# Three expert feed-forward blocks by sorted tiles of rows in place of all rows through all experts

## The chip, the cores and the metric

The kernel runs on one core of a Trainium2 chip. The metric is device time in microseconds (us) of one execution of the whole program. Five engines work side by side, each with its own queue of instructions and with semaphores between them: TensorE (PE) multiplies, VectorE (DVE) and ScalarE (ACT) work on elements, GpSimd (POOL) does small arithmetic and can issue DMAs with a list of row numbers, and SyncE (SP) issues DMAs.

## The reference

A decoder of twelve blocks runs over 16 batches of 256 rows with 128 columns, all in fp32. Three of the blocks are mixtures of experts, and only they are changed.

```python
# L0_ffn (E=16 experts, K=4 chosen, hidden 128); x is 16 x 256 rows of 128 in all
xn = xf * rsqrt(mean(xf * xf) + EPS) * norm_scale
logits = xn @ wg + bg
vals, idx = top_k(logits, K);  gates = softmax(vals)
h = einsum('th,ehd->etd', xn, w1) + b1          # every row through every expert
s = a * sigmoid(ALPHA * a) * (b + 1.0)          # a, b: even and odd columns of h, clipped
y = einsum('eti,eih->eth', s, w2) + b2
t = einsum('eth,te->th', y, gate_full)          # gate_full is zero for 12 of the 16 experts
# L1_ffn: E=8, K=2, hidden 256, silu(p1) * p2, plus the mean of S=2 shared experts
# L2_ffn: 4 usable experts, K=2, hidden 704, silu(p1) * p3, no biases
# the decoder: x = x + block(layernorm(x)) for
#   L0_attn, L0_xattn, L0_ffn, L1_attn, L1_xattn, L1_ffn, L2_attn, L2_xattn, L2_ffn, L3_attn, L3_xattn, L3_ffn
```

For each row only K experts have a gate that isn't zero, so a row needs 4 of 16, 2 of 8 and 2 of 4 experts.

## The kernel before

Everything is one unrolled program. A unit is one batch (256 rows, two halves t of 128) of one stage; the stages are a0, x0, f0, a1, x1, f1, o, a2, f2, a3, a4, f3 (L102): a is attention, x cross attention, o the attention with offsets, f a feed-forward block. `STREAMS` = 4 lanes each take every fourth unit, stage after stage, and a planner (`Plan`, L265) merges the steps of the four lanes (`steps_of`, L141) into one order with the spans of L189 to L226. Every engine runs its part of that order strictly, so an engine's queue is this list, and an instruction that waits holds up all behind it. Lanes go from one stage to the next without meeting: while one lane is in the last unit of a stage, another is in the first of the next.

In f0, f1 and f2 all experts run for all rows. A chunk is 128 columns of the hidden layer of an expert: f0 has 16 chunks per batch, f1 has 20 (16 of the routed experts, 4 of the two shared ones), f2 has 22, so 256, 320 and 352 chunks in all. `hidden` (L948 and L950) multiplies the transposed rows `xnT` by the two first matrices, 128x256 each; DVE, ACT (and in f0 POOL, L1841) make the hidden chunk from the bank; `down` (L967) multiplies it by the third, two halves of 128x128, and sums an expert's chunks in a bank. `add_output` (L1685) multiplies the sum by the gate of the row and adds it to x, two instructions per expert and batch. The gates come from `route_choice`, `route_weights` and `route_gates`. The weights of a stage's experts lie in SBUF, loaded as one group by ACT's queue a stage ahead. Rows and results don't leave SBUF in these blocks, and SP has nothing to issue there.

POOL computes the inverse root of each unit's variance (L1826 to L1831, 13 small instructions), and DVE's `xn` (L1348) waits for it. SP issues the DMAs of the attention stages (L1909 to L1934), which put q and k in place for the heads.

## Time and profile before

| | us |
|---|---|
| median of 3 runs | 4171.18 (4169.86 to 4171.28) |
| the profiled execution | 4173.23 |
| its span in the trace | 4171.4 |
| PE busy | 3472.2 (83%) |
| DVE busy | 2871.5 (69%) |
| ACT busy | 1567.4 (38%) |
| POOL busy | 836.3 (20%) |

The page has one row for each engine with its busy time, then the span in 40 slices of 104 us, each a digit of busy tenths, and under them the TensorE clock that was granted (9 is 90% or more of 2.4 GHz, 5 is 1.2 GHz). The chain that ended last follows the end of the program back to what released each step. The queries of the trace give the same for any stretch, line or engine.

### The profile page before, as it was taken

The page shows a single profiled execution, that of the slowest core. Times are in us where ns is not written, and L with a number is a line of the kernel's source. Part 1 is how long each engine was busy: PE and PEld are TensorE (multiplying, and loading weights), DVE is VectorE, ACT ScalarE, POOL GpSimd, SP SyncE. Part 2 cuts the span into 40 slices and gives each one's busy share as a digit, 9 for nine tenths or more (in the row PEclk, how much of TensorE's full clock was granted, in tenths as well). Part 3 has the DMA queues.
Part 4 walks back from the last instruction along what each step waited for, and adds up shares of the span by engine and source line. Part 5 has one row for each costly group of instructions (what it writes and reads, how often), then busy time and mean ns, then how long its engine had stood idle before and what let it go on. Part 6 is the DMA issues. An engine that isn't in the chain of part 4 may idle for free.

```text
span 4171.4 us, 77110 instructions
## 1 busy us (share of the span) xinstructions
PE 3472.2 (83%) x27060; PEld 2580.5 (62%) x27060; DVE 2871.5 (69%) x8713; ACT 1567.4 (38%) x3422; POOL 836.3 (20%) x2836
## 2 busy tenths in 40 slices
PE   3666678888788789999999999976799998897667
PEld 1333467767444678888666666654688886454346
DVE  4776478888678456666888888856444445886566
ACT  1555554554355224444211111124433333453443
POOL 2111256676111220000001000011100000111123
PEclk8998579999899679999999999988899999998889
DMA  3111000000221000000010000011000001211110
GB/s 115 45 43 26 1 1 12 1 1 11 79 52 44 1 1 9 1 1 1 1 43 1 1 1 1 8 31 44 15 1 1 1 1 32 51 48 38 44 39 20
DMA packets 163957, 90.56 MB, mean 22 GB/s; under 512 B 48662, under 2 KB 160278, under 8 KB 162934
## 3 DMA queue, kind: packets, MB, share of 16 engines
q1 hardware_dynamic: 162570, 70.97, 6.9%
q10 hardware_dynamic: 1008, 14.65, 0.9%
q8 instruction: 223, 3.65, 0.4%
q14 instruction: 156, 1.28, 0.1%
HBM read 27.97 MB, written 2.30 MB: 7 GB/s over the span
## 4 chain that ended last, share of the span: by engine, by line
PE 49%; DVE 26%; issue 7%; POOL 6%; ACT 6%; SPq 4%; DMA 2%; DVEq 0%; ACTq 0%; POOLq 0%
PE banks L967 10%; PE banks L948 8%; PE banks L950 8%; SPq L1918 3%; DVE negm L1439 3%; PE banks L1064 3%; ACT work L1094 2%; PE banks L849 2%; POOL work L1841 2%; DVE negm L1436 2%; ACT work L1131 2%; PE banks L1052 2%; PE banks L825 1%; DVE k_stack L1788 1%; PE banks L662 1%
## 5 line engine op out<-in xcount | busy, mean ns | idle before, releaser
L967 PEld LDWEIGHTS banks<-weights,work 128*128 128x128 f32 (+1 forms) x4096 | 599.0, 196 | 109.8 <-DVE work L1664 36.8
L967 PE MATMUL banks<-weights,work 128*128 128x128 f32 (+1 forms) x4096 | 630.9, 284 | 28.3 <-ACT work L1200 21.9
L948 PE MATMUL banks<-xnT,weights 128*128 128x256 f32 x1984 | 616.0, 395 | 24.8 <-ACT work L1200 21.1
L1826 POOL TENSOR_SCALAR rstd<-var 128x2 int32<-128x2 int32 (+1 forms) x192 | 38.0, 198 | 2967.3 <-DVE var L1336 2965.2
L1131 ACT ACTIVATE work<-banks 128x384 f32<-128x384 f32 (+1 forms) x896 | 426.1, 536 | 371.0 <-PE banks L754 120.6
L950 PE MATMUL banks<-xnT,weights 128*128 128x256 f32 x1856 | 563.6, 386 | 0.0
L1094 ACT ACTIVATE work<-banks 128x512 f32<-128x512 f32 (+3 forms) x432 | 219.5, 515 | 634.7 <-PE banks L1019 412.7
L950 PEld LDWEIGHTS banks<-xnT,weights 128*128 128x128 f32 x1856 | 360.7, 194 | 51.3
L948 PEld LDWEIGHTS banks<-xnT,weights 128*128 128x128 f32 x1984 | 321.1, 196 | 49.1 <-ACT work L1200 24.2
L1685 DVE SCALAR_TENSOR_TENSOR x<-banks,gates,x 128x128 f32<-128x128 f32 x960 | 287.9, 344 | 57.9 <-PE banks L967 46.3
L1841 POOL TENSOR_SCALAR work<-work 128x256 f32<-128x256 f32 x256 | 293.0, 1144 | 141.7 <-ACT work L1198 128.4
L1674 DVE SCALAR_TENSOR_TENSOR work<-banks,work 128x256 f32<-128x256 f32 x352 | 144.8, 423 | 225.7 <-ACT work L1204 157.6
L1439 DVE TENSOR_REDUCE negm<-banks 128x2 f32<-128x512 f32 (+1 forms) x384 | 241.2, 683 | 68.9 <-PE banks L730 68.2
L1204 ACT ACTIVATE work<-banks 128x256 f32<-128x256 f32 x352 | 133.5, 384 | 322.9 <-PE banks L950 315.7
L1204 ACT ACTIVATE work<-banks,weights 128x256 f32<-128x256 f32 x320 | 148.5, 474 | 250.6 <-PE banks L950 232.1
L662 PE MATMUL banks<-weights,xn 128*128 128x128 f32 x384 | 93.9, 334 | 145.4 <-DVE xn L1348 143.3
L1198 ACT ACTIVATE work<-banks,f_b3p 128x256 f32<-128x256 f32 x256 | 121.0, 473 | 243.4 <-DVE work L1655 243.2
L1436 DVE TENSOR_REDUCE negm<-banks 128x1 f32<-128x256 f32 x512 | 211.5, 413 | 0.0
L1674 DVE SCALAR_TENSOR_TENSOR work<-banks,weights,work 128x256 f32<-128x256 f32 x320 | 148.9, 479 | 67.1 <-ACT work L1204 65.9
L1348 DVE TENSOR_SCALAR xn<-x,mv,rstd 128x128 f32<-128x128 f32 x384 | 116.3, 345 | 113.2 <-POOL rstd L1831 112.6
L1435 DVE TENSOR_REDUCE negm<-banks 128x1 f32<-128x128 f32 x512 | 144.7, 283 | 65.7 <-PE banks L719 64.4
L1052 PE MATMUL banks<-work,spread 64*128 64x256 f32 x1216 | 182.4, 404 | 0.0
(256 smaller groups left out, 6510.0 us busy)
## 6 DMA issues: line engine op xcount, KB each, us to landing
q_stack<-work SPq DMA_DIRECT2D x480, 64.0 KB, 2.0
k_stack<-work SPq DMA_DIRECT2D x288, 64.0 KB, 2.0
q_stack<-in_rows_q SPq DMA_DIRECT2D x100, 64.0 KB, 2.2
weights<-in_packed ACTq DMA_DIRECT2D x1, 4226.0 KB, 13.7
weights<-in_packed ACTq DMA_DIRECT2D x1, 3932.0 KB, 14.2
weights<-in_packed ACTq DMA_DIRECT2D x1, 3168.5 KB, 13.5
k_stack<-work SPq DMA_DIRECT2D x192, 16.0 KB, 1.8
q_stack<-negmT SPq DMA_DIRECT2D x160, 12.0 KB
```

What stands on the lines that cost most here:

```text
L948: mm = pe.matmul(ps[:, 0:SEQ], w(f"{f}_w1")[:, c * P:(c + 1) * P], xnT[:, lane, :], start=True, stop=True)
L950: mm = pe.matmul(ps[:, SEQ:2 * SEQ], w(f"{f}_w3")[:, c * P:(c + 1) * P], xnT[:, lane, :], start=True, stop=True)
L967: mm = pe.matmul(banks_t[:, acc, t * P:(t + 1) * P], hid[p0:p1, lane, chunk % 3, t * P:(t + 1) * P], w(f"{f}_w2")[p0:p1, chunk * P:(chunk ...
L1052: mm = pe.matmul(ps[:, u * SEQ:(u + 1) * SEQ], spread[rows, 2 * (k % 2) + u, :], PT[rows, lane, c, :], start=True, stop=True)
L1094: act.activation(dst, src, ACT.Copy, **kw).then_inc(done.s, 1)
L1131: act.activation(probs[:, lane, c % PROB_SLOTS, odd, 0:width], ps[:, 0:width], ACT.Exp, scale=HD ** -0.5 if s == "a3" else 1.0).then_inc(p ...
L1204: act.activation(sg[:, lane, c % 2, :], ps[:, 0:SEQ], ACT.Silu, bias=bias).then_inc(sg_ready.s, 1)
L1436: ins = dve.tensor_reduce(negm[:, lane, 1, heads], ps[:, P:3 * P], AX.X, ALU.max, negate=True)
L1439: ins = dve.tensor_reduce(negm[:, lane, :, heads], v, AX.X, ALU.max, negate=True)
L1674: dve.scalar_tensor_tensor(out=hid[:, lane, c % 3, :], in0=ps[:, SEQ:2 * SEQ], scalar=bias, in1=sg[:, lane, c % 2, :], op0=ALU.add, op1=AL ...
L1685: ins = dve.scalar_tensor_tensor(out=xt, in0=banks_t[:, banks.at("y", f, b, e)[0], t * P:(t + 1) * P], scalar=gates[:, lane * TT + t, e:e ...
L1841: pool.tensor_scalar(ub[:, lane, c % 2, :], ub[:, lane, c % 2, :], -6.0, 8.0, ALU.max, ALU.min).then_inc(u_ready.s, 1)
```

## The change

For each of f0, f1 and f2 the rows are sorted by expert through DRAM. The stage list grows by g, t and c for each block, and the order is cut into runs (`RUNS_OF`): (x0, f0), g0, t0, (c0, a1), (x1, f1), g1, t1, (c1, o), (a2, f2), g2, t2, (c2, a3). In a run of two stages a lane does both for its batch, then takes its next batch.

- f: norm, logits, `choose` (top K on DVE, gates), `place` (PE counts with `earlier` and `ones` how many rows of each expert come before, DVE turns that into row numbers `slots`), then POOL writes the 128 rows of each half once for each chosen expert to `rows_in` by indirect DMA, 2 x K DMAs per batch. f1 keeps its two shared experts as 4 chunks in this stage. The norm of the lane's next unit waits until these DMAs have read `xn`.
- g: after the last `place`, DVE makes `table`: which expert and which 256 rows each tile takes. SP puts zeros behind each expert's rows (1 + E DMAs, 17, 9 and 5), each with a number that it reads from `pad_row`.
- t: the number of tiles is fixed at the most that there can be, 79, 39 and 35. Each tile has 1, 2 or 6 chunks. SP reads the tile's row from `table` (a TENSOR_LOAD and three register instructions), loads 128 KB of rows, reads `table` again, loads the tile's weights (192 KB, 384 KB, 1088 KB), and stores 128 KB of results. PE transposes the rows first. A tile has one `down` chunk of lag in place of three.
- c: POOL fetches the K results of each row, 2 x K indirect DMAs per batch, and `combine` on DVE adds them to x with the gates.

The steps in `needs` wait for all units of the step named: no table before the last `place`, no rows before the table, no gather before the last tile. The experts' weights are copied once within DRAM into one block for each expert (`set_experts`, on ACT's queue: f0 at the start, f1 and f2 in a1). Groups of weights in SBUF shrink to what isn't routed. Chunks before and after: 256, 320, 352 against 79, 78 + 64, 210.

```diff
+REGION = (B + 1) * SEQ
+TILES = {f: (B * SEQ * k + e * (SEQ - 1)) // SEQ for f, (e, k) in EXPERTS.items()}
+PARTS_AT = {"t0": (0, P, 2 * P), "t1": (0, 2 * P, 4 * P), "t2": (0, HID2, 2 * HID2)}
+CHUNKS = {"t0": 1, "t1": 2, "t2": -(-HID2 // P), "f1": 2 * S1, "f3": CH3}
+DOWN_LAG = {"t0": 1, "t1": 1, "t2": 1, "f1": 3, "f3": 3}
+WIDTH = {t: PARTS_AT[t][2] + CHUNKS[t] * P for t in PARTS_AT}
+
+AHEAD = {"t0": 8, "t1": 8, "t2": 4}
+TILE_COLS = max(AHEAD[t] * WIDTH[t] for t in WIDTH)
+
...
+RUNS_OF = [("a0",), ("x0", "f0"), ("g0",), ("t0",), ("c0", "a1"), ("x1", "f1"), ("g1",), ("t1",), ("c1", "o"), ("a2", "f2"),
+           ("g2",), ("t2",), ("c2", "a3"), ("a4",), ("f3",)]
...
+        biased = [("biased", s, b)] * (s != "f2")
+        chunks = [("chunk", s, b, c) for c in range(CHUNKS[s] + DOWN_LAG[s])] if s in CHUNKS else []
+        return (norm + [("logits", s, b), ("choose", s, b), ("place", s, b)] + chunks[:2] + biased + chunks[2:]
+                + ([("emit", s, b)] if chunks else []))
+    if s[0] == "g":
+        return [("table", s, b)]
+    if s[0] == "t":
+        n, ahead = count_of(s), AHEAD[s]
+        first = [("rows", s, b)] + [("weights", s, j) for j in range(b, ahead, STREAMS)] if b < STREAMS else []
+        return (first + [("turn_rows", s, b)] + [("rows", s, j) for j in (b + STREAMS,) if j < n]
+                + [("chunk", s, b, c) for c in range(CHUNKS[s] + DOWN_LAG[s])] + [("emit", s, b)]
+                + [("weights", s, j) for j in (b + ahead,) if j < n])
+    if s[0] == "c":
+        return [("gather", s, b), ("combine", s, b)]
+    return norm + [("logits", s, b)] + [("chunk", s, b, c) for c in range(CHUNKS[s] + DOWN_LAG[s] + 1)] + [("select", s, b)]
+
...
+def needs(v):
+
+    step, s, *_ = v
+    return {"table": ("place", FFN_OF.get(s)), "rows": ("table", "g" + str(s)[1:]), "weights": ("table", "g" + str(s)[1:]),
+            "gather": ("emit", "t" + str(s)[1:])}.get(step)
...
+                if left.get(needs(v)):
+                    continue
...
+            def turn_rows(t, j):
+                lane = stream_of(t, j)
+                _, ps, full = take(banks, ("rows", t, j), xnT_ready, t, j)
+                pe.wait_ge(rows_loaded[lane].s, rows_loaded[lane].at(t, j))
+                for i in range(TT):
+                    mm = pe.transpose(ps[:, i * P:(i + 1) * P], xn[:, lane, i, :], ident)
+                mm.then_inc(full, 1)
...
+            def place(f, b):
+                lane = stream_of(f, b)
+                e = EXPERTS[f][0]
+                _, ps, full = take(banks, ("counts", f, b), counted, f, b)
+                pe.wait_ge(hot_ready.s, hot_ready.at(f, b))
+
+                first, second = (em[:, lane * TT + t, 0:e] for t in range(TT))
+                pe.matmul(ps[:, 0:e], earlier[:, :], first, start=True, stop=True)
+                pe.matmul(ps[:, e:2 * e], earlier[:, :], second, start=True, stop=False)
+                pe.matmul(ps[:, e:2 * e], ones[:, :], first, start=False, stop=True)
+                pe.matmul(ps[:, 2 * e:3 * e], ones[:, :], first, start=True, stop=False)
+                pe.matmul(ps[:, 2 * e:3 * e], ones[:, :], second, start=False, stop=True).then_inc(full, 1)
+                if f != "f2":
+                    output_biases(f, b)
 
...
+                ahead = plan.ahead_of.get((s, b), "  ")
+                if ahead[0] in EXPERTS:
+                    after(scattered[lane], *ahead)
...
+            def place(f, b):
+
+                lane = stream_of(f, b)
+                mine = slice(lane * TT, (lane + 1) * TT)
+                e, k = EXPERTS[f]
+                ps = see(banks, "counts", f, b)
+                start = base[:, int(f[1]), 0:e]
+                order = [key[1] for step, *key in plan.steps if step == "place" and key[0] == f]
+                if b != order[0]:
+                    after(counted, f, order[order.index(b) - 1])
+                link(dve.tensor_tensor(lg[:, mine, 0:e], ps[:, 0:TT * e].rearrange("p (t e) -> p t e", t=TT),
+                                       start.unsqueeze(1).to_broadcast([P, TT, e]), ALU.add))
+                dve.tensor_tensor(start, start, ps[:, TT * e:(TT + 1) * e], ALU.add).then_inc(counted.s, 1)
+                each = picked[:, lane, :, 0:k, 0:e]
+                link(dve.tensor_tensor(each, hot[:, lane, :, 0:k, 0:e],
+                                       lg[:, mine, 0:e].unsqueeze(2).to_broadcast([P, TT, k, e]), ALU.mult))
+                link(dve.tensor_reduce(topf[:, mine, 0:k], each, AX.X, ALU.add))
+                dve.tensor_copy(slots[:, b, :, 0:k], topf[:, mine, 0:k]).then_inc(slots_ready.s, 1)
...
+            def make_table(g, _):
+
+                f = FFN_OF[g]
+                e, n = EXPERTS[f][0], TILES[f]
+                last = [key for step, *key in plan.steps if step == "place" and key[0] == f][-1]
+                after(counted, *last)
+                start = base[:, int(f[1]), 0:e]
+                dve.tensor_copy(pad_row[:, 0:e], start).then_inc(pads_ready.s, 1)
+                a, z = per_expert[:, 0, 0, 0:e], per_expert[:, 0, 1, 0:e]
+                link(dve.scalar_tensor_tensor(out=a, in0=w("sixteen")[:, 0:e], scalar=-float(REGION), in1=start,
+                                              op0=ALU.mult, op1=ALU.add))
...
+                dve.tensor_scalar(table[:, 1, 0:n], kept, float(P), None, ALU.mult)
+                link(dve.scalar_tensor_tensor(out=row, in0=expert, scalar=float(REGION // SEQ), in1=row, op0=ALU.mult, op1=ALU.add))
+
+                dve.tensor_scalar(table[:, 0, 0:n], row, float(SEQ), None, ALU.mult).then_inc(table_ready.s, 1)
+                after(table_ready, g, 0)
+                if f != "f2":
+                    biases_of_tiles(f, passed, other, kept)
...
+                if b >= STREAMS:
+                    after(stored[lane], f, b - STREAMS)
+                dve.tensor_copy(ybuf[:, lane, :, :].rearrange("p t d -> p (t d)"), ps).then_inc(emitted.s, 1)
+
+            def combine(c, b):
+                lane = stream_of(c, b)
+                after(fetched[lane], c, b)
+                n = EXPERTS[FFN_OF[c]][1]
+                for k in range(n):
+                    for t in range(TT):
+                        xt = x[:, b, t, :]
+                        ins = dve.scalar_tensor_tensor(out=xt, in0=gathered[:, lane, t, k, :], scalar=chosen_gate[:, b, t, k:k + 1],
+                                                       in1=xt, op0=ALU.mult, op1=ALU.add)
+                    if k < n - 1:
+                        link(ins)
+                ins.then_inc(combined.s, 1)
+                after(combined, c, b)
...
+            def rows_to_experts(f, b):
+                lane = stream_of(f, b)
+                after(slots_ready, f, b)
+                for t in range(TT):
+                    for k in range(EXPERTS[f][1]):
+                        pool.indirect_dma_start(rows_in[f], bass.IndirectOffsetOnAxis(slots[:, b, t, k:k + 1], 0),
+                                                xn[:, lane, t, :], None).then_inc(scattered[lane].s, 16)
...
+            def rows_from_experts(c, b):
+                lane = stream_of(c, b)
+                f = FFN_OF[c]
+                if b < STREAMS:
+                    after(places_ready, "g" + f[1], 0)
+                    for ring in stored:
+                        pool.wait_ge(ring.s, max(v for k, v in ring.values.items() if k[0] == "t" + f[1]))
+                else:
+                    after(out_taken, *plan.ahead_of[c, b])
+                for t in range(TT):
+                    for k in range(EXPERTS[f][1]):
+                        pool.indirect_dma_start(gathered[:, lane, t, k, :], None, rows_out[f],
+                                                bass.IndirectOffsetOnAxis(slots[:, b, t, k:k + 1], 0)).then_inc(fetched[lane].s, 16)
...
+            def set_pads(g, _):
+
+                f = FFN_OF[g]
+                zeros = kpad[:, 0:TT, 0:P]
+                n = EXPERTS[f][0]
+                sp.dma_start(rows_in[f][n * REGION:, :].rearrange("(t p) d -> p t d", p=P),
+                             kpad[:, 0, 0:P].unsqueeze(1).to_broadcast([P, TT * n, P])).then_inc(pads_set.s, 16)
+                after(pads_ready, g, 0)
+                for e in range(n):
+                    at = sp.value_load(pad_row[0:1, e:e + 1], min_val=e * REGION, max_val=e * REGION + B * SEQ)
+                    sp.dma_start(rows_in[f][bass.ds(at, SEQ), :].rearrange("(t p) d -> p t d", p=P), zeros).then_inc(pads_set.s, 16)
+                after(table_ready, g, 0)
+                sp.wait_ge(experts_set[f], 16 * len(runs_of_experts(f)))
+
+            def tile_rows(t, j):
+
+                f = FFN_OF[t]
+                at = sp.value_load(table[0:1, 0, j:j + 1], min_val=0, max_val=EXPERTS[f][0] * (REGION + SEQ) - SEQ)
+                return rows_in[f][bass.ds(at, SEQ), :].rearrange("(t p) d -> p t d", p=P)
+
+            def load_rows(t, j):
+                lane = stream_of(t, j)
+                if j < STREAMS:
+                    f, g = FFN_OF[t], "g" + t[1]
+                    after(pads_set, g, 0)
+                    for ring in scattered:
+                        sp.wait_ge(ring.s, max(v for k, v in ring.values.items() if k[0] == f))
+                else:
+                    slot, n = banks.at("rows", t, j - STREAMS)
+                    sp.wait_ge(banks.full[slot], n)
+                sp.dma_start(xn[:, lane, :, :], tile_rows(t, j)).then_inc(rows_loaded[lane].s, 16)
+
+            def load_weights(t, j):
+                f, ring = FFN_OF[t], weights_loaded[j % AHEAD[t]]
+                if j >= AHEAD[t]:
+                    after(hid_used, t, j - AHEAD[t], CHUNKS[t] - 1)
+                at = sp.value_load(table[0:1, 1, j:j + 1], min_val=0, max_val=(EXPERTS[f][0] - 1) * P)
+                sp.dma_start(tile_weights(t, j), experts[f][bass.ds(at, P), :]).then_inc(ring.s, 16)
+
+            def store_rows(t, j):
+                if t in TILES_OF:
+                    lane = stream_of(t, j)
+                    after(emitted, t, j)
+                    to = rows_out[TILES_OF[t]][j * SEQ:(j + 1) * SEQ, :].rearrange("(t p) d -> p t d", p=P)
+                    sp.dma_start(to, ybuf[:, lane, :, :]).then_inc(stored[lane].s, 16)
+
             def store(f, b):
                 if f == "f3":
                     after(x_final, f, b)
...
+            def set_experts(f):
+                if f in sparse:
+                    for to, source in runs_of_experts(f):
+                        act.dma_start(to, source).then_inc(experts_set[f], 16)
...
-            def add_output(f, b, e):
-                lane = stream_of(f, b)
-
-                after(hid_used, f, b, ENDS[f, e], e)
-                if e:
-                    after(y_added, f, b, e - 1)
-                for t in range(TT):
-                    xt = x[:, b, t, :]
-                    ins = dve.scalar_tensor_tensor(out=xt, in0=banks_t[:, banks.at("y", f, b, e)[0], t * P:(t + 1) * P],
-                                                   scalar=gates[:, lane * TT + t, e:e + 1], in1=xt, op0=ALU.mult, op1=ALU.add)
-                ins.then_inc(y_added.s, 1)
...
```

The names in the orders below: `rstd` and `newton` are the inverse root, `work` is the shared scratch of the lanes, `rows_f` is `rows_in`, `out_f` is `rows_out`, `experts_f` the sorted weights.

POOL in f0, where its work before is the second half of the chunks (L1841) between two inverse roots:

```order
L1841 TENSOR_SCALAR work<-work 128x256 [waits u_in] x16
L1826 TENSOR_SCALAR rstd<-var 128x4 [waits variance_ready]
L1828 TENSOR_TENSOR newton<-rstd 128x4 [waits pool_done]
L1829 TENSOR_TENSOR newton<-newton,var 128x4 [waits pool_done]
L1830 TENSOR_SCALAR newton<-newton 128x4 [waits pool_done]
L1831 TENSOR_TENSOR rstd<-rstd,newton 128x4 [waits pool_done]
```

POOL in the same place of the changed kernel, in the run (x0, f0):

```order
L2116 DMA rows_f<-xn,slots 73728x128 [waits slots_ready]
L2116 DMA rows_f<-xn,slots 73728x128 x7
L2093 TENSOR_SCALAR rstd<-var 128x2 [waits variance_ready]
L2095 TENSOR_TENSOR newton<-rstd 128x2 [waits pool_done]
L2096 TENSOR_TENSOR newton<-newton,var 128x2 [waits pool_done]
L2097 TENSOR_SCALAR newton<-newton 128x2 [waits pool_done]
L2098 TENSOR_TENSOR rstd<-rstd,newton 128x2 [waits pool_done]
```

Eight indirect DMAs now stand between two inverse roots of each batch and the two of the next, and the inverse roots of all four lanes stand behind them.

SP before, between the last stores of a0 and the first of a1, which is all that it has around f0:

```order
L1934 DMA q_stack<-negmT 3x8x256 [waits negmT_ready]
L1934 DMA q_stack<-negmT 3x8x256
L1909 DMA q_stack<-in_rows_q 16x2048 [waits part0]
L1912 DMA k_stack<-image_k 16x2048
L1914 DMA q_stack<-in_rows_q 16x2048
L1914 DMA k_stack<-in_rows_q 16x2048
```

SP in the middle of t0 of the changed kernel:

```order
L2271 DMA out_f<-work 128x2x128 [waits emitted]
L2263 TENSOR_LOAD table [waits hid_used]
L2263 ISA x2
L2264 ISA
L2264 DMA weights<-experts_f 128x384
L2271 DMA out_f<-work 128x2x128 [waits emitted] x2
L2244 TENSOR_LOAD table [waits bank_full2]
L2244 ISA x2
L2257 ISA
L2257 DMA xn<-rows_f 128x2x128
```

Between the attention stages SP now has three DMAs and two look-ups for every tile, 79 times in t0, with the stores' wait for the end of a tile (`emitted`) ahead of the next tile's loads.

## Rows read from the trace of the kernel before

**Rows 1.** The page: busy time and share of each engine, and the granted clock.
```profile
PE 3472.2 (83%) x27060; PEld 2580.5 (62%) x27060; DVE 2871.5 (69%) x8713; ACT 1567.4 (38%) x3422; POOL 836.3 (20%) x2836
PEclk8998579999899679999999999988899999998889
```

**Rows 2.** The chain of work that ended last, by engine and by line.
```profile
PE 49%; DVE 26%; issue 7%; POOL 6%; ACT 6%; SPq 4%; DMA 2%; DVEq 0%; ACTq 0%; POOLq 0%
```

**Rows 3.** Busy time of each engine by stretch (x: instructions), one for each stage.
```profile
core 0: us, PE busy (x) PEld busy (x) DVE busy (x) ACT busy (x) POOL busy (x), PEclk, DMA share, GB/s
...
410.00:555.00 145.00, 93.76 (x397) 66.99 (x397) 74.04 (x317) 70.14 (x145) 40.72 (x208) 0.54 0.00 1
555.00:1050.00 495.00, 409.88 (x2236) 353.93 (x2235) 421.58 (x1456) 249.36 (x590) 337.29 (x463) 0.94 0.02 5
1050.00:1370.00 320.00, 264.79 (x3377) 144.01 (x3375) 237.76 (x879) 151.00 (x355) 44.83 (x223) 0.94 0.21 57
1370.00:1530.00 160.00, 124.77 (x623) 108.52 (x618) 74.68 (x299) 32.73 (x122) 40.64 (x195) 0.64 0.00 1
1530.00:2010.00 480.00, 467.11 (x2886) 420.80 (x2886) 311.69 (x1070) 207.25 (x408) 42.46 (x208) 0.99 0.01 3
2010.00:2720.00 710.00, 682.00 (x4515) 483.43 (x4514) 616.87 (x1035) 103.33 (x191) 69.21 (x208) 0.99 0.03 9
2720.00:2955.00 235.00, 157.85 (x1665) 104.82 (x1666) 138.88 (x430) 75.88 (x157) 38.35 (x195) 0.84 0.16 37
2955.00:3503.00 548.00, 533.01 (x3198) 461.90 (x3197) 246.04 (x897) 199.32 (x439) 42.25 (x217) 0.97 0.01 3
3503.00:3800.00 297.00, 257.55 (x3171) 146.45 (x3170) 249.68 (x879) 140.81 (x324) 39.52 (x200) 0.96 0.20 50
```

**Rows 4.** The same by stretches of 100 us: f1, f2 and a1 in their middle.
```profile
1600.00:1700.00 100.00, 97.78 (x605) 89.10 (x605) 63.92 (x222) 43.05 (x85) 7.61 (x39) 1.00 0.03 9
3200.00:3300.00 100.00, 100.00 (x597) 88.02 (x596) 47.00 (x174) 35.79 (x82) 7.61 (x39) 1.00 0.00 1
1200.00:1300.00 100.00, 88.04 (x1188) 47.10 (x1186) 82.18 (x305) 52.50 (x123) 12.90 (x66) 1.00 0.20 51
```

**Rows 5.** The chain in order of time in x0: start, length, what.
```profile
487.41 0.96 PE banks L861 x2
...
495.17 0.96 PE banks L861 x2
...
502.94 0.96 PE banks L861 x2
```

**Rows 6.** Groups of instructions: busy us, mean ns of one, idle before them.
```profile
L1685 DVE SCALAR_TENSOR_TENSOR x<-banks,gates,x 128x128 f32<-128x128 f32 x960 | 287.9, 344 | 57.9 <-PE banks L967 46.3 <-DVE x L1685 8.4
L1828 POOL TENSOR_TENSOR newton<-rstd 128x2 f32<-128x2 f32 (+1 forms) x576 | 130.5, 227 | 46.0
L1841 POOL TENSOR_SCALAR work<-work 128x256 f32<-128x256 f32 x256 | 293.0, 1144 | 141.7 <-ACT work L1198 128.4
```

**Rows 7.** The same, DVE in f0 alone: the routing's instructions.
```profile
L1592 DVE TENSOR_REDUCE em<-work 128x32 f32<-128x128 f32 x16 | 5.9, 370 | 0.6
L1602 DVE RECIPROCAL rsum<-rsum 128x2 f32<-128x2 f32 x16 | 2.7, 166 | 0.5
```

**Rows 8.** SP in order of time: start, time that the issue took, DMAs.
```profile
0.73 1.97 SPq L1871 DMA_DIRECT2D x<-in_x  x4
...
210.11 1.87 SPq L1918 DMA_DIRECT2D q_stack<-work  x3
```

**Rows 9.** ACT's DMA issues at the start, in the same view.
```profile
4.99 0.86 ACTq L1240 DMA_DIRECT2D weights<-in_packed  x2
```

**Rows 10.** DMA issues: count, KB each, median us from issue to landing.
```profile
q_stack<-work SPq DMA_DIRECT2D x480, 64.0 KB, 2.0
...
weights<-in_packed ACTq DMA_DIRECT2D x1, 4226.0 KB, 13.7
```

**Rows 11.** DMA queue: packets, MB, share of 16 engines over the span.
```profile
q1 hardware_dynamic: 162570, 70.97, 6.9%
```

536 lines of the change are left out of this document (340 added, 196 removed).

## The prediction

> **What bounds the kernel now.** I read the page first. TensorE is busy 83% of the span and DVE 69% [rows 1], and the chain that ended last lies 49% on PE and 26% on DVE [rows 2]: no single engine is the bound everywhere. So I cut the span by stage [rows 3]. In f1, o and f2 PE is busy 97% of the stretch; f0 has PE at 83% and DVE at 85%; a1 and a3 have both at 74 to 87%; in x0 and x1 PE is busy 65 to 78% at a granted clock of 0.54 and 0.64, so mostly at the lower level of 1.2 GHz. The three blocks that change take 495, 480 and 548 us, 1523 of 4171. SP and POOL, which will carry the sorting, have almost nothing there: POOL is busy 337 us in f0 and about 42 in each of the others.
>
> **What is removed.** A batch of f1 has 20 chunks of 8 matmul records (two passes for each of four products) and some 10 for norm, logits and biases; 605 records in 100 us at full clock [rows 4] make 28.1 us per batch, so a chunk costs (28.1 - 1.9)/20 = 1.3 us of PE. f2 gives the same: 190 records, 31.8 us for 22 chunks. Chunks fall from 928 to 431, which frees 497 x 1.3 = 646 us of PE; 153 tiles with two transposes give back about 0.6 us each. DVE loses 960 additions of 344 ns [rows 6]. PE can't give more than some 550 us, and what follows asks how much of that the new waits take. I take the three blocks with the stages that now share a run with them.
>
> **Prices that no row shows.** Two operations are new. T is POOL's time for one indirect DMA of 128 rows. Nearest rows: SP needs 0.49 us to issue a DMA of 256 such pieces and 0.62 us for q_stack [rows 8]; a 64 KB DMA lands 2.0 us after its issue [rows 10], and if POOL stayed with it that long, T is 2.0. Below zero is excluded, POOL does nothing of this now. Range 0.5 to 2.0; POOL's instructions run slower than DVE's (1144 ns for 128x256, 227 ns for two columns [rows 6]), so I take 1.3, the middle. L is SP's time for one look-up, a read of SBUF and three register instructions. Ends: 0.2 us, the price of a tiny instruction [rows 6, 7], and 1.8 us, nearly a DMA's round trip [rows 10]. I take 0.95.
> The traces put the issue at 0.5 to 0.6 us and say nothing of what a software queue adds. The Trainium skill (DMA: Bandwidth & Descriptors, Anatomy of one DMA) gives about 2.0 us plus the bytes over 436 GB/s for a DMA from GpSimd, and its rules for kernel authors say that under 64 KB one pays mostly overhead, which speaks against 512 DMAs of 64 KB. If the 2.15 us were POOL's own time, the sum would be that of the second rival; if it only delays the landing, the sum stands. No row here shows which. The same page (Latency and other measured facts) has a floor of about 600 ns for a tensor load; with it as the read and small register instructions L would be near my 0.95.
>
> **f0.** x0 now repeats every 7.77 us on the chain [rows 5], so with four lanes a unit takes 31 us. The head of f0 adds some 20: inverse root 13 x 0.3 = 3.9 (227 ns and 0.08 idle [rows 6]), 27 small DVE instructions of 0.17 to 0.37 [rows 7], some 7, the rest products at half clock, copies and hand-overs. That alone would give (31 + 20)/4 = 13 us per batch, 15 with the wait of the next norm for the scatter. POOL's queue needs more: 8T + 2 x 3.9 = 18.2 us, and it is in order, so every lane's inverse root stands behind another lane's eight DMAs. I take 18.5: 16 x 18.5 = 296 us.
> Then nothing may start before the last batch is placed. Four lanes that end 18.5 us apart leave 6 such stretches idle, 28 us over four lanes. The table on DVE (four passes of 1264 columns and some 20 small instructions, 10 us) lies beside SP's 16 pads of L + 0.55 = 24 us and their landing; with the first rows' look-up, load and transposes that is 33 us.
> t0: PE needs 1.9 us per tile at full clock, DVE 1.4, POOL 1.1 [rows 6], the DMA engines 453 KB at 308 KB/us [rows 10], 1.5 us. SP needs three issues of 0.55 and two look-ups, 3.55 us. **SP becomes the bound of t0**, and the stores that wait for a tile's end ahead of the next loads cost a little more: 3.8, 79 x 3.8 = 300 us. If SP were free, PE's 1.9 to 2.3 would be next. The last tile and its store take 10.
> c0 and a1: a1 now has 211 records per batch and 1188 per 100 us [rows 4], 17.8 us. `combine` adds 8 x 344 ns = 2.75 us to DVE's 14.6, and at the 82% that DVE reaches there that is 3 us more per batch, 48 us. POOL has 8T + 3.9 = 14.3 of the 20.8 us and stays hidden. The first gather (8T + 2) and the lanes that start 10 us apart (1.5 x 10) cost 27. So 320 + 48 + 27 = 395.
> Sum: 296 + 28 + 33 + 300 + 10 + 395 = 1062, against 145 + 495 + 320 = 960 [rows 3]: **102 us lost**.
>
> **f1.** x1 takes 10 us per batch; the head of f1 with the shared experts' 4 chunks and lag adds 30 us to a unit of 40, and PE 7.8 us to 7.8, part of it at low clock: 18.5 x 16 = 296. Drain 28, table and 8 pads 18. t1: PE 2 x 1.3 + 0.6 = 3.2, SP 3.8: 39 x 3.8 = 148, end 10. c1 and o: o is PE's (96%), so the 1.4 us of DVE per batch cost 20 of 22 at most, the start 15: 745 with o's 710. Scatter and gather of 4T = 5 us hide behind 18 and 44 us. Sum 1245 against 160 + 480 + 710 = 1350: **105 saved**.
>
> **f2.** a2 takes 14.7 us per batch, 59 for a unit; with 18 for the head 77/4 = 19, 304. Drain 28, table and 4 pads 13. t2: 35 tiles of 6 x 1.3 + 0.6 = 8.4 us on PE, 294; SP's 3.8 and the 1344 KB of DMA, 4.4 us, hide behind that. End 10. c2 and a3: 297 + 20 + 15 = 332. Sum 981 against 235 + 548 + 297 = 1080: **99 saved**.
>
> **Copies.** 10.6 MB within DRAM in some 12,000 pieces. A packet of SP's queue took 6.9% of 16 x 4171 us over 162570, 28 ns [rows 11]: 20 us on 16 engines if they read and write at that rate. ACT issues about 23 DMAs of 0.43 [rows 9], 16 of them in a1. Most lies beside a0, and a1 uses a fifth of the DMA engines [rows 3]. I take 20, between 0 (all hidden) and 60 (a1's stacks wait for the rest).
>
> **The sum.** 4171.4 - 960 - 1350 - 1080 = 781 is untouched; 781 + 1062 + 1245 + 981 + 20 = 4089, and 2 us lie outside the span (4173.23 against 4171.4). The profiled execution is 2 above the median of 4171.18, so the forecast in medians is **4088 us**, 2% faster. Of 550 us taken from PE, all but 85 go into waits.
>
> **The rivals.**
> 1. *Cheap look-ups.* If L is 0.4, SP needs 2.45 us per tile and t0 goes to 2.7 with PE near: 79 x 1.1 + 39 x 0.5 + 28 pads x 0.55 = 122 us less, and T of 1.0 takes 16 x 2.4 = 38 more: 3928. For it: register work is simple, and SP's issues here are steady. Against: no row shows a read into a register at all.
> 2. *POOL's queue is the bound of the run (x0, f0).* With T = 2.0: 23.8 us per batch, 24.3 taken, 16 x 5.8 = 93; drains, first gathers and staggers 30 more: 4211, slower. It decides from T = 1.85. For it: q_stack's 2.0 us to landing; against: SP's issue of the same bytes is 0.62.
> 3. *SP's look-ups are the bound, slower than before.* With L = 1.5 a tile takes 4.9 us: 79 x 1.1 + 39 x 1.1 + 28 x 0.55 = 145: 4233. The point from which the change loses is L = 1.27. For it: each look-up is a serial read that nothing overlaps in SP's queue; against: only that a DMA's full round trip, write included, is 2.0.
> That the change doesn't do less work is no rival: the number of tiles is fixed, whatever the routing.
>
> **How the numbers follow.** Forecast 44%, rival 1 27%, rival 2 12%, rival 3 17%. About 0.2%, 8 us, is what a measurement of this kernel can tell from no change, so faster means under 4163 and slower over 4180. The forecast's own spread of 70 us leaves 38 of its 44 on the faster side, 3 at the same, 3 slower; rival 1 is all faster, rival 2 gives 1, 2 and 9, rival 3 all slower. Faster 66%, same 5%, slower 29%. Range: the low end is rival 1 with 50 us of error in heads and drains, 3880; the high end rival 3 with as much, 4280. L = 0.2 with T = 0.5, or 1.8 with 2.0, lie outside, some 15%.
>
> **What the profile of the changed kernel would show.** In t0 SP's queue has no gaps and a tile every 3.8 us; in t1 nearly the same; in t2 PE is over 95% busy with 8.4 us per tile. POOL's eight scatters take 10 us and `xn` waits for the inverse root behind them, 18.5 us per batch. Between the last `place` and the first transposed tile of t0 PE is idle for about 33 us, and again 28 us of thin work before. The span from x0's start to a1's end is 1062 us. It is wrong if the indirect DMAs or the look-ups have other prices, or if the heads of the blocks, which I built from pieces, are longer than 20, 30 and 18 us: 5 us more in each is 4 x 5 = 20 us per block.

## The result, and the profile after

| | us, median | range of the runs |
|---|---|---|
| kernel before, beside it | 4170.95 | |
| changed kernel | 4462.78 | 4446.13 to 4481.57 |
| ratio | 1.070, 95% interval 1.066 to 1.074 | |
| forecast | 4088, range 3880 to 4280 | |

The change makes the kernel 7% slower. The sign and the range were missed.

The page of the changed kernel (its profiled execution spans 4444.4 us), which answers to [rows 1, 2, 11]:

```profile
PE 3152.1 (71%) x23742; PEld 2183.3 (49%) x23742; DVE 2604.0 (59%) x7914; ACT 1289.0 (29%) x2835; POOL 1138.4 (26%) x3172
...
PEclk7998555686888766679999999975558997998789
...
q0 software_dynamic: 16384, 33.59, 2.7%
...
PE 47%; DVE 23%; POOL 10%; issue 7%; ACT 5%; SPq 4%; DMA 3%; ACTq 0%; DVEq 0%; POOLq 0%
```

PE is busy 320 us less than before and DVE 268 us less, so the work did go away; both stand still for more of the span. The clock row stands at 5 to 8 tenths from the fifth slice to the eighteenth, where before it was mostly at 9, and at 5 to 7 again from the 27th to the 30th. By stretches, which answer to [rows 3]. The cuts lie at the barriers, and otherwise as long behind a stage's first statistics as the cuts of before do:

```profile
core 0: us, PE busy (x) PEld busy (x) DVE busy (x) ACT busy (x) POOL busy (x), PEclk, DMA share, GB/s
402.00:725.00 323.00, 178.56 (x717) 130.82 (x717) 180.86 (x848) 84.10 (x193) 191.82 (x505) 0.53 0.08 25
725.00:748.00 23.00, 0.77 (x4) 0.47 (x3) 22.20 (x32) 0.00 (x0) 10.04 (x9) 0.50 0.43 126
748.00:1044.00 296.00, 194.09 (x790) 148.48 (x790) 100.12 (x240) 97.88 (x238) 90.17 (x79) 0.77 0.45 127
1044.00:1487.00 443.00, 299.23 (x3286) 155.64 (x3286) 280.94 (x1008) 153.26 (x345) 169.66 (x362) 0.79 0.29 75
1487.00:1935.00 448.00, 312.42 (x1612) 264.86 (x1610) 195.94 (x898) 124.02 (x279) 140.98 (x454) 0.69 0.03 10
1935.00:1950.00 15.00, 0.14 (x1) 0.18 (x2) 11.65 (x38) 0.00 (x0) 0.00 (x0) 0.60 0.29 80
1950.00:2077.00 127.00, 117.62 (x702) 103.51 (x702) 51.02 (x117) 48.27 (x117) 0.00 (x0) 0.95 0.74 208
2077.00:2883.00 806.00, 707.72 (x4568) 500.97 (x4570) 652.19 (x1112) 109.28 (x194) 148.36 (x298) 0.95 0.03 7
2883.00:3341.00 458.00, 272.46 (x2122) 183.52 (x2122) 221.02 (x929) 93.75 (x208) 134.57 (x450) 0.63 0.13 30
3341.00:3669.00 328.00, 310.73 (x1750) 253.22 (x1750) 108.86 (x272) 95.19 (x246) 4.10 (x4) 0.97 0.45 150
3669.00:4053.00 384.00, 277.50 (x3131) 154.97 (x3132) 274.66 (x950) 143.89 (x323) 106.20 (x285) 0.88 0.21 52
```

They are, in this order: the run x0,f0; g0; t0; c0,a1; the run x1,f1; g1; t1; c1,o; the run a2,f2; g2 with t2; c2,a3. Set against the kernel before and the forecast's terms:

| stretch | before | forecast | after | miss |
|---|---|---|---|---|
| x0,f0 to the end of t0 | 640 | 667 | 642 | -25 |
| c0,a1 | 320 | 395 | 443 | +48 |
| x1,f1 to the end of t1 | 640 | 500 | 590 | +90 |
| c1,o | 710 | 745 | 806 | +61 |
| a2,f2 to the end of t2 | 783 | 649 | 786 | +137 |
| c2,a3 | 297 | 332 | 384 | +52 |
| the rest (with 20 for copies) | 781 | 801 | 793 | -8 |

The misses add up to 355 us, the profiled span less the forecast's 4089. Two runs that route (x1,f1 and a2,f2) and the three stages that add the experts' rows up carry all of it; the tiles with their tables came out 24 and 34 us under the forecast in the first two blocks and 11 over it in the third. The three c stretches begin at a barrier now and did not before, so they hold their stage's start, which the forecast had priced at 27, 15 and 15 us. What holds each of these is read from the time that a unit takes, below always the time from the fifth norm of a stage to its fourteenth, over nine:

| us per batch | x0, f0 | a1 | x1, f1 | o | a2, f2 | a3 |
|---|---|---|---|---|---|---|
| before (f0, f1 and f2 with the experts) | 8.2 + 30.8 | 19.5 | 10.3 + 28.5 | 45.9 | 13.7 + 30.9 | 19.4 |
| after | 21.3 | 26.4 | 27.3 | 51.2 | 27.1 | 23.8 |
| forecast | 18.5 | | 18.5 | | 19 | |

The run x1,f1 first. In order of time the changed kernel's chain there repeats to a hundredth (start, length, what):

```profile
1587.02 5.10 PE banks L1090 x16
...
1596.94 3.57 PE banks L972 x16
...
1614.33 5.10 PE banks L1090 x16
...
1624.25 3.57 PE banks L972 x16
...
1641.63 5.10 PE banks L1090 x16
...
1651.56 3.57 PE banks L972 x16
```

L1090 is the shared experts' first products in f1, L972 the output of x1. Between them stand some 85 pieces, of which a third are gaps of 0.02 to 0.14 us and the rest work of 0.04 to 1.4 us, on PE, DVE and ACT by turns, each released by the one ahead of it, from several lanes: 27.3 us in which no engine is full (PE busy 70% at a clock of 0.69, DVE 44%, POOL 31%).

In the run x0,f0 the chain goes over POOL:

```profile
603.17 0.27 issue
603.44 1.02 POOL rows_f L2116
604.46 0.31 issue
604.76 0.98 POOL rows_f L2116
...
613.41 0.20 POOL rstd L2093
...
617.02 0.61 DVE xn L1528 x2
```

Eight scatters take 9.9 us, one every 1.26, the inverse root of the next lane 3.6, and 7.8 us of norm, x0's products and the counts' products at half clock close the loop of 21.3.

### The profile page after: what moved, and what is told of

It reads as the page before. It is cut to its first block, busy times and chain, and to the rows that moved or that the text cites. A ratio compares the mean times of both kernels' runs of the same rounds, so it can differ in the third digit from the quotient of the medians.

```text
span 4444.4 us, 70209 instructions
## 1 busy us (share of the span) xinstructions
PE 3152.1 (71%) x23742; PEld 2183.3 (49%) x23742; DVE 2604.0 (59%) x7914; ACT 1289.0 (29%) x2835; POOL 1138.4 (26%) x3172
## 3 DMA queue, kind: packets, MB, share of 16 engines
q14 instruction: 154, 1.26, 0.1%
## 4 chain that ended last, share of the span: by engine, by line
PE 47%; DVE 23%; POOL 10%; issue 7%; ACT 5%; SPq 4%; DMA 3%; ACTq 0%; DVEq 0%; POOLq 0%
PE banks L1090 10%; PE banks L1107 5%; PE banks L1216 5%; POOL rows_f L2116 4%; PE banks L1204 3%; DVE negm L1619 2%; PE banks L972 2%; ACT work L1246 2%; ACT work L1283 2%; SPq L2209 2%; POOL work L2108 2%; DVE x L1906 2%; DVE xn L1528 1%; PE banks L785 1%; DVE negm L1616 1%
## 5 line engine op out<-in xcount | busy, mean ns | idle before, releaser
L1090 PE MATMUL banks<-xnT,weights 128*128 128x256 f32 (+1 forms) x1852 | 532.7, 425 | 10.0 <-DMA weights<-experts_f 5.6
L1246 ACT ACTIVATE work<-banks 128x512 f32<-128x512 f32 (+4 forms) x512 | 250.0, 494 | 764.3 <-PE banks L1171 259.8
L2130 POOL DMA_INDIRECT work<-out_f,slots x256 | 251.8, 984 | 720.5 <-DMA out_f<-work 473.8
L1090 PEld LDWEIGHTS banks<-xnT,weights 128*128 128x128 f32 (+1 forms) x1852 | 360.6, 212 | 82.3 <-issue 15.4
L1107 PE MATMUL banks<-weights,work 128*128 128x128 f32 (+1 forms) x1980 | 321.0, 292 | 90.0 <-DVE work L1958 88.0
L1107 PEld LDWEIGHTS banks<-weights,work 128*128 128x128 f32 (+1 forms) x1980 | 282.3, 198 | 147.4 <-DVE work L1958 112.3
L2116 POOL DMA_INDIRECT rows_f<-xn,slots x256 | 250.6, 979 | 354.0 <-DVE slots L1807 289.9
L1216 PE MATMUL banks<-q_stack,weights 128*128 128x256 f32 x640 | 163.5, 399 | 38.2 <-DVE q_stack L2054 38.2
L917 PE MATMUL banks<-work,vaug 128*9 128x256 f32 x1536 | 126.4, 403 | 76.0 <-ACT work L1283 74.4
L1216 PEld LDWEIGHTS banks<-q_stack,weights 128*128 128x128 f32 x640 | 116.7, 192 | 79.0 <-DVE q_stack L2054 54.0
```

The lines of the kernel that those rows point to most:

```text
L1090: mm = pe.matmul(ps[0:n, i * SEQ:(i + 1) * SEQ], weights, xnT[:, lane, :], start=True, stop=True)
L1107: mm = pe.matmul(banks_t[:, acc, t * P:(t + 1) * P], hid[0:n, lane, c % 3, t * P:(t + 1) * P], weights, start=c == 0 and t == 0, stop=c == ...
L1216: mm = pe.matmul(banks_t[:, acc, 0:SEQ], ident, value_prod(lane, k - 1, half)[:, u, :], start=(k == 1 and half == 0 and u == 0), stop=((k ...
L1246: act.activation(dst, src, ACT.Copy, **kw).then_inc(done.s, 1)
L2116: pool.indirect_dma_start(rows_in[f], bass.IndirectOffsetOnAxis(slots[:, b, t, k:k + 1], 0), xn[:, lane, t, :], None).then_inc(scattered[l ...
L2130: pool.indirect_dma_start(gathered[:, lane, t, k, :], None, rows_out[f], bass.IndirectOffsetOnAxis(slots[:, b, t, k:k + 1], 0)).then_inc(f ...
```

## The experiments

Where an experiment touches stretches that lie apart, each is read by itself. All ratios are to the kernel before.

**e1: every stage a run of its own.**

```diff
-RUNS_OF = [("a0",), ("x0", "f0"), ("g0",), ("t0",), ("c0", "a1"), ("x1", "f1"), ...
+RUNS_OF = [(s,) for s in STAGES]
-                    after(out_taken, *plan.ahead_of[c, b])
+                    ahead = plan.ahead_of[c, b]
+                    after(combined if ahead[0][0] == "c" else out_taken, *ahead)
```

> The same units, but the planner takes every stage as a run of its own: all of x0, then all of f0's routing, c0 before a1, and so on; nothing is left out. The changed kernel took 4463 us. Theory A, the chain through the lanes: in the mixed runs every batch passes a fixed loop of hand-overs (27.3 us per batch in x1 with f1's routing), none of the engines being full; unmixed, the routing stages have short steps only and fall to about 10 us for x1 and 13 for f1, and c before a costs its own 12 us per batch for f0 and 7 for f1 and f2, but gives a1, o and a3 their old 20, 44 and 18.6 us back. Then c0+a1 is 192+320 = 512 against 456 measured, c1+o 112+710 = 822 against 820, c2+a3 112+297 = 409 against 415, and x1+f1 370 against 437: 4463 - 20 to -70 = 4390 to 4440. Rival B, POOL's queue: where only POOL is the bound, splitting changes nothing for the x,f runs and costs 16 x 2 in the c runs: 4480 to 4550. Rival C, the granted clock: runs with little PE work have it at 0.5, more of them now: 4500 and more.

4375.15 us, 1.050 (1.046 to 1.053): less than the changed kernel, as theory A alone had it, and 15 us under that theory's 4390. Windows of this kernel over the runs x1 with f1 and a2 with f2, and over a1 (columns as above):

```profile
1518.00:1922.00 404.00, 324.04 (x1926) 264.30 (x1924) 212.57 (x978) 136.27 (x319) 145.32 (x480) 0.78 0.05 15
2804.00:3273.00 469.00, 304.68 (x2519) 216.97 (x2518) 273.88 (x1021) 102.82 (x223) 140.68 (x476) 0.74 0.13 31
1240.00:1480.00 240.00, 192.39 (x2476) 102.72 (x2474) 178.34 (x656) 110.71 (x256) 30.40 (x156) 0.94 0.31 84
```

From the first statistics to the table, x1 with f1 takes 404 us in place of 484, a2 with f2 469 in place of 528: 139 us that only the order of the same instructions had cost. Per batch 10.5 + 12.1 and 13.8 + 9.2. So mixing is not all of the miss either: unmixed, the two still need 22.6 and 23.0 us where the forecast had 18.5 and 19. But the unmixed stages have bounds of their own. In the middle of f2 the chain of this kernel runs over POOL alone for batch after batch, four scatters and the next inverse root, 8.5 us where the mean is 9.2:

```profile
3181.42 1.00 POOL rows_f L2115
...
3186.29 0.20 POOL rstd L2092
...
3189.94 1.01 POOL rows_f L2115
```

In f0 it is the same with eight scatters, 13.7 us, and in f1 the chain goes over PE, ACT and DVE by turns (PE busy 81% at a clock of 0.84 from 1710 to 1890). x0 with f0 is 8.3 + 13.6 apart, 12 us worse in all. a1, o and a3 are back at 19.5, 45.9 and 19.3 us per batch, but the gathers ahead of them, which then hide behind nothing, take what that gives: c0 with a1 467 us (407 mixed), c1 with o 742 (736), c2 with a3 389 (377).

**e2: the gathers left out.**

```diff
-                for t in range(TT):
-                    for k in range(EXPERTS[f][1]):
-                        pool.indirect_dma_start(gathered[:, lane, t, k, :], None, rows_out[f], ...)
+                pool.memset(gathered[:, lane, 0, 0, 0:2], 0.0).then_inc(fetched[lane].s, 16)
```

> The 256 gathers on POOL are left out, one tiny POOL instruction in the place of a batch's eight or four; combine adds whatever stands in its buffer, so the output is wrong in the experts' part, and all the rest runs as it did. Theory A (latency along a lane): a lane loses 8 x 1.25 + 2.2 = 12.2 us per batch of c0, 7.2 in c1 and c2, over four lanes 3.0 and 1.8 us per batch: 48 + 29 + 29 = 106 us less, with 4463 about 4357. Rival B (POOL's queue, the inverse roots standing behind gathers, is what made a1, o and a3 some 8, 7 and 7 us per batch longer): all of the 136 + 110 + 118 us above the old stages but combine's own 16 x (2.75 + 1.4 + 1.4) = 89 come back, 275 less: 4190. Rival D (the time is combine's and the new order's, not the gathers'): under 40 us less.

4441.05 us, 1.064 (1.060 to 1.067): 22 us less. a1, o and a3 stand at 26.3, 51.2 and 23.6. Neither POOL's queue nor the gathers' latency is what holds these stages in this order, against theory A's 106 us as well as B's 275; it is rival D's case (under 40).

**e3: filler matmuls ahead of the norms.**

```diff
+                if s in ("x0", "f0", "x1", "f1", "a2", "f2"):
+                    for _ in range(12):
+                        pe.transpose(ps[:, 0:P], ident, ident)
                 pe.wait_ge(xn_ready.s, xn_ready.at(s, b))
```

> Nothing is left out; 12 matmuls of 128x128 that nobody reads stand ahead of each norm's transposes in x0, f0, x1, f1, a2 and f2, where PE waits for xn, so that PE idles less. They cost 12 x 0.21 = 2.6 us at full clock and twice that at half, 24 of them per batch of a mixed run. Rival C (the low granted clock, 0.51, 0.69 and 0.60 in the three mixed runs, is the cause): it rises towards 1.0 and the chain's PE half shortens: of 16 x (20 + 27 + 27) = 1180 us the PE part of a half shrinks by a third, 150 to 200 us less, less what the fillers add: 4300 to 4400. Theory A (the chain of hand-overs in program order): part of the fillers lands in the chain and the clock gain pays it back at best: 4440 to 4560, with the clock row higher in any case if idling is what lowers it.

4453.07 us, 1.068 (1.065 to 1.072). The same window of the changed kernel and of this one, in x1,f1:

```profile
1500.00:1900.00 400.00, 277.84 (x1378) 239.03 (x1378) 178.81 (x816) 106.11 (x244) 128.18 (x420) 0.68 0.03 10
```

and with the fillers:

```profile
1500.00:1900.00 400.00, 291.55 (x1709) 253.70 (x1709) 181.29 (x820) 106.36 (x245) 128.06 (x420) 0.80 0.03 10
```

The granted clock rose from 0.68 to 0.80, and the loop is still 27.29 us per batch (its sixteen products even take 5.34 us in place of 5.10). The low clock is a consequence of PE's idling here; lifting it this way brings nothing. That is rival C refuted in the form tried, with fillers that are partly on the chain themselves; a kernel with the clock raised and no fillers can't be made.

**e4: the inverse root on DVE.** The 13 instructions of `inverse_root` are issued by DVE behind `var`, for x0, f0, x1, f1, a2 and f2, and dropped from POOL:

```diff
+                if s in OWN_ROOT:
+                    link(dve.tensor_scalar(y.bitcast(I32), vv.bitcast(I32), -0.5, ROOT_GUESS, ALU.mult, ALU.add))
+                    for i in range(3):
...
+                    ins.then_inc(root_ready.s, 1)
```

> Nothing is left out; the inverse root of x0, f0, x1, f1, a2 and f2 is computed by DVE (13 instructions of some 0.15 to 0.2 us, 2.6 us) right behind the statistics, in place of POOL (3.6 us behind another lane's scatters). Rival B (POOL's in-order queue of scatters and inverse roots is the bound of the mixed runs): x0 with f0 goes from 20 to about 13 us per batch or to POOL's bare 10.2, 110 us less, x1,f1 and a2,f2 by 5 us per batch each, 160 less: 4463 - 270 = 4190. Theory A: the chain loses one hand-over in f0, where POOL's scatters and root stand in it whole (13.8 of 21.3 us), but not in f1 and f2, where POOL is not on the chain: x0,f0 to about 16 us, 60 us less, and f1 and f2 within 1 us per batch, slower if anything since DVE has 5 us more per batch: 4390 to 4450.

4552.42 us, 1.092 (1.089 to 1.095), slower than either theory had it. Per batch x0,f0 goes from 21.3 to 22.7, x1,f1 from 27.3 to 34.2, a2,f2 from 27.1 to 23.9. The two inverse roots stand on x1,f1's chain with 5.1 us on DVE, and the loop grows by more than they take; in a2,f2, where two inverse roots on POOL (7.1 us) stood on the chain, the first of them behind another lane's four scatters, the move pays. So what an edit brings depends on whether the loop of that run passes the instruction, not on which engine has room.

**e5: the order mended.**

```diff
-..., ("x1", "f1"), ... ("a2", "f2"), ...
+..., ("x1",), ("f1",), ... ("a2",), ("f2",), ...
-        "turn_rows": 1.5, "emit": 1.5, "gather": 4, "combine": 1,
+        "turn_rows": 1.5, "emit": 1.5, "gather": 0, "combine": 0,
```

> Nothing is left out, only the planner's numbers change: x1 and f1, and a2 and f2, are runs of their own, x0 with f0 and the three c stages stay in mixed runs, and gather and combine count 0 in the planner's clock (4 and 1 before), which puts a1, o and a3 into exactly the order that they had in the kernel before. The stages lie apart in time, so each is read by itself. Theory A (the order in which the planner lays the four lanes makes the loops): x1+f1 falls from 484 to 404 us and a2+f2 from 528 to 469 as with all stages apart, 139 less; a1 falls from 26.4 us per batch to 19.5 plus what combine adds to DVE, 22, o from 51.2 to 47.5, a3 from 23.8 to 21, together 16 x (4.4 + 3.7 + 2.8) = 174 less at most: 4463 - 139 - 174 = 4150, with half of the second 4240. Rival D (combine and the gathers' landing cost what they cost, whatever the order): a1, o and a3 keep 26, 51 and 24 us: 4324.

4267.14 us, 1.023 (1.020 to 1.026), 196 less than the changed kernel and between the two expectations. x1,f1 and a2,f2 are again 404 and 469 us; o falls to 46.8 per batch. But a1 stays at 26.4, and a3 rises to 25.2, although their attention steps now follow one another in the very order of the kernel before. The chain of this kernel in a1, in order of time:

```profile
1185.82 0.43 DVE x L1540
1186.25 0.26 issue
1186.51 0.98 POOL work L2130
...
1194.07 0.95 POOL work L2130
1195.02 0.30 issue
1195.33 2.96 DMA work<-out_f,slots
...
1198.31 0.63 DVE x L1906 x2
```

A lane's gathers can start only when its last unit has given up its buffer (L1540); from there 12 us, eight gathers and a landing, pass before DVE may add the first row (L1906), and in this order they are on the loop. The order of the changed kernel had avoided that and paid elsewhere.

**e6: each look-up twice.**

```diff
+                sp.value_load(table[0:1, 0, j:j + 1], ...)
                 at = sp.value_load(table[0:1, 0, j:j + 1], ...)
```

> Nothing is left out; each of SP's two look-ups per tile is made twice. The prediction had SP as the bound of t0 and t1 with L = 0.95 us per look-up. If it is, a tile of t0 goes from 3.75 to 4.8 or 5.6 us and t0 by 80 to 150 us, t1 by 40 to 75: 4580 to 4690. If t0 is held by the chain DVE, ACT, POOL, DVE, PE of each tile, as the chain of the changed kernel has it, with SP waiting for the tiles' ends, the row loads come 1.0 us later in each lane's round of 15 us and little of it shows: 0 to 0.25 us per tile, 4463 to 4490.

4555.42 us, 1.092 (1.088 to 1.096), 93 us more. SP in order of time in t1, first of the changed kernel, then of this one (start, time that the issue took):

```profile
2002.85 0.39 SPq L2257 DMA_DIRECT2D xn<-rows_f  x1
2004.02 0.35 SPq L2264 DMA_DIRECT2D weights<-experts_f  x1
2004.41 0.43 SPq L2271 DMA_DIRECT2D out_f<-work  x1
2005.60 0.38 SPq L2257 DMA_DIRECT2D xn<-rows_f  x1
```

and with every look-up made twice:

```profile
2063.77 0.38 SPq L2258 DMA_DIRECT2D xn<-rows_f  x1
2065.47 0.35 SPq L2266 DMA_DIRECT2D weights<-experts_f  x1
2065.86 0.43 SPq L2273 DMA_DIRECT2D out_f<-work  x1
2067.94 0.37 SPq L2258 DMA_DIRECT2D xn<-rows_f  x1
```

A look-up is the time between an issue's end and the next issue: 0.78 us, and for two 1.32 ahead of the weights and 1.65 behind a store. A turn of SP is 2.75 us and has no gap; with the second look-ups it is 4.17. Tile for tile (between stores, the ends left out) t1 goes from 2.81 to 3.98 us and t0 from 3.60 to 4.27. With their tables the two blocks grew by 39 and 45 us, so t0 by less than the 80 to 150 that SP as its bound was to give, and by more than the 20 at most of the other case. In t1 SP's queue is full, as forecast, with PE full beside it (80.00 of 80 us busy from 1980 on). In t0 SP has slack, and the second look-ups use it up: SP's waits for tiles' ends there fall from 74.5 us (45 times) to 16.7 (8 times), and its turn of 4.17 is then nearly the whole 4.27.

**e7: t0's clamp on DVE.**

```diff
-                pool.tensor_scalar(ub[:, lane, c % 2, :], ub[:, lane, c % 2, :], -6.0, 8.0, ALU.max,
-                                   ALU.min).then_inc(u_ready.s, 1)
+                after(u_in, f, b, c)
+                link(dve.tensor_scalar(ub[:, lane, c % 2, :], ub[:, lane, c % 2, :], -6.0, 8.0, ALU.max, ALU.min))
```

> Nothing is left out; in t0 the clamp of the second half (128x256, 1.07 to 1.3 us on POOL, 81 times) is done by DVE, right ahead of its product. Theory: the tile's chain is the bound of t0, not SP and not PE. It loses 1.2 us and one hand-over and gains 0.3 to 0.4 us on DVE, 0.8 us per tile of the critical lane; in the profile one tile in every chain turn of 6 us has the clamp on it for two tiles, so 0.4 us per tile: 79 x 0.4 = 32 us less, up to 60 if PE then keeps a higher clock: 4400 to 4430. If SP bounds t0, nothing changes: 4455 to 4470.

4415.49 us, 1.059 (1.056 to 1.061), 47 us less. A tile of t0 goes from 3.60 to 3.10 us. The chain of each tile (PE, DVE, ACT, POOL, DVE, PE) was the bound of t0, and the clock went from 0.78 to 0.90 with it (both from 800 to 960 us); how much of the 47 us the clock gave isn't separated.

**e8: POOL made busier.**

```diff
+                        link(pool.memset(idle_work[:, 0:256], 0.0))
                         pool.indirect_dma_start(rows_in[f], ...
```

> Nothing is left out; a 128x256 memset that nobody reads stands on POOL ahead of each of the 256 scatters, with a wait for its end; by POOL's other 128x256 instructions it takes 0.3 to 1.1 us, so POOL has 3 to 9 us more per batch in f0 and 1.5 to 4.5 in f1 and f2. Where POOL's queue is the bound (x0 with f0, 13.8 of 21.3 us on its chain) all of it shows, 8 x m x 16; theory A says that in x1,f1 and a2,f2, where the scatters are on no chain, nothing shows until the lane's next norm waits for them. With m = 0.5: 64 us in f0, 0 to 10 in the two others, 4530 in all. Rival B (POOL's queue holds all three mixed runs): 64 + 32 + 32, 4590.

4519.16 us, 1.083 (1.080 to 1.086). The tile's own line (least, median and largest time in ns, first and last start):

```profile
L2117 POOL MEMSET idle_work<- x256: 311/325/337, 441.1 to 3412.3; 128x256 f32 x128
```

and in order of time:

```profile
608.40 1.03 POOL L2118 DMA_INDIRECT rows_f<-xn,slots  x1 [0.28 <-POOL idle_work L2117]
609.44 0.32 POOL L2117 MEMSET idle_work<- 128x256 f32 x1
610.04 0.97 POOL L2118 DMA_INDIRECT rows_f<-xn,slots  x1 [0.28 <-POOL idle_work L2117]
```

A scatter every 1.6 us in place of 1.26: 2.7 us per batch in f0 and 1.4 in f1 and f2. x0,f0 grew by 2.5 us per batch, a2,f2 by 1.4, x1,f1 by 0.0. That tells POOL's place in each loop: whole in the first and the third, none in the second. Rival B holds for two of the three runs, and not for the one between them; theory A's "on no chain" was wrong for a2,f2.

**e9: combine's additions left out, and another number for f1's statistics.**

```diff
-                        ins = dve.scalar_tensor_tensor(out=xt, in0=gathered[:, lane, t, k, :], ...)
+                dve.memset(gathered[:, lane, 0, 0, 0:2], 0.0).then_inc(combined.s, 1)
-        ("stats", "f1"): 13.64, ...
+        ("stats", "f1"): 5.5, ...
```

> Two edits in stretches that lie apart. First, combine's additions (8 or 4 DVE instructions of 0.31 us per batch) are left out, one tiny one in their place, the gathers kept, so the experts' part is missing from the output. Second, the planner's number for f1's statistics is 5.5 in place of 13.64, which gives the mixed run x1,f1 another order of the same steps; nothing is left out there. If combine's own work is what a1, o and a3 lost, they fall by 2.5, 1.3 and 1.3 us per batch to 23.9, 49.9 and 22.5, 80 us in all. If it is the place of combine in DVE's order, which holds another lane's softmax back and lets PE idle and its clock fall (0.79 in a1 against 0.93 before), more comes back: a1 to 20 to 21, o to 47, a3 to 20, 16 x (6 + 4 + 3.5) = 215 us. For x1,f1, by theory A the loop of 27.3 us changes with the order, by 2 us per batch or more either way; if it were a resource (PE at its clock, POOL), it would stay at 27.3.

4454.97 us, 1.069 (1.067 to 1.072). a1, o and a3 go to 25.5, 50.0 and 24.0: 0.9, 1.2 and nothing, less than the additions' own 2.5, 1.3 and 1.3. x1,f1 goes from 27.3 to 29.9 us per batch by one number in the planner's table and no work changed: the order alone moves that loop, as theory A has it.

**e10: what helped, together.** x and f runs apart, gather and combine at 0, e7's clamp, e4's root for f0 alone.

> Nothing is left out; the edits that helped, together: x1 and f1, a2 and f2, and also x0 and f0 as runs of their own, gather and combine 0 in the planner's clock, t0's clamp on DVE, and f0's inverse root (and only that) on DVE. From e5's 4267: t0 48 us less as in e7; x0+f0 383 us when apart with POOL as f0's bound at 13.6 us per batch (8 x 1.25 + 3.6), without the root 10.2 to 11: 383 - 16 x 3 = 335 against 375 in the mixed run, 40 less: 4180, between 4150 and 4215, so about the kernel before.

4197.48 us, 1.007 (1.005 to 1.009), within the expected range. Without the inverse root on POOL f0 takes 10.4 us per batch (13.6 with it), which is POOL's eight scatters and a wait of 0.25 us: there the queue is full. A tile of t0 takes 2.78 us, SP's own turn, and SP's waits for tiles' ends are down to 12.5 us: with the tile's chain shortened SP is the bound of t0 after all.

**e11: as e10, combine of c1 and c2 on POOL.** One product and two sums of `pool.tensor_tensor` in place of the four DVE instructions.

> Nothing is left out; as e10, and combine of c1 and c2 is done by POOL, one product of 128x512 and two sums of 128x256, some 2.2 + 2 x 1.1 = 4.4 us per batch, in place of DVE's 1.3. If combine's place in DVE's order is what a3 and o lose, a3 goes from 25.2 to 20 and o from 46.8 to 46 us per batch: 80 + 13 = 90 less than e10, 4090, faster than the kernel before. If the loop only moves to POOL, where gathers (5), root (3.6) and sums (4.4) follow one another in order with a landing of 2.2 us between, a3 stays at 23 to 26: 4160 to 4200.

4216.19 us, 1.012 (1.009 to 1.016): o 45.9, but a3 27.0 us per batch: the second case, and slower than its 26 and its 4200.

**e12: as e10, but the planner told what a gather and a combine take.**

```diff
-        "gather": 0, "combine": 0,
+        "gather": 7.2, "combine": 1.3, ("gather", "c0"): 12.3, ("combine", "c0"): 2.5,
```

> Nothing is left out; as e10, but the planner is told what a gather and a combine take (12.3 and 2.5 us in c0, 7.2 and 1.3 in c1 and c2) in place of 0, so that other lanes' work stands ahead of a combine that would wait. If DVE waits for the gathers ahead of combine, a1 and a3 gain 3 to 5 us per batch, 100 us: 4080. If the gathers are no part of it, as their removal said, the order is only another one and a1, o and a3 change by less than 2 us per batch, with either sign: 4150 to 4210.

4406.26 us, 1.058 (1.056 to 1.060). 209 us more than e10, outside both cases: a1 27.5, o 54.6, a3 26.9. True durations in the table make a worse order than zeros.

**e13: gathers one unit ahead.** The buffer lies in columns of `weights` that only the tiles use, so a gather waits for the lane's last `combine` and no more:

```diff
-        gathered = both(0, TT, 4, P)
+        gathered = wt[:, 0:STREAMS * TT * 4 * P].rearrange("p (b t k d) -> p b t k d", b=STREAMS, t=TT, k=4)
-        return [("gather", s, b), ("combine", s, b)]
+        return [("gather", s, b)] * (b < STREAMS) + [("combine", s, b)]
+def ahead_gather(s, b):
+    return [("gather", C_OF[s], b + STREAMS)] if s in C_OF and b + STREAMS < B else []
-                    after(out_taken, *plan.ahead_of[c, b])
+                    after(combined, c, b - STREAMS)
```

> The changed kernel with one idea altered, nothing left out: the rows that combine adds are gathered one unit of the lane earlier, into columns of the weights' tile that are idle in these stages, so that they lie there long before combine runs; gather and combine count 0 in the planner's clock, so the attention's steps have the old order. If DVE's wait for the gather in combine is the cause, a1 goes from 26.4 to 19.5 + 2.5 = 22 us per batch or a little less, o from 51 to 46.5, a3 from 24 to 20.5: 16 x (4.4 + 4.6 + 3.5) = 200 less: 4463 - 200 = 4263. Of this the old order alone gave o its 4.4 in e5 (and a3 lost 1.3 by it), so what tells is a1 and a3: 22 and 20.5, or still 25 to 26.

4307.83 us, 1.035 (1.032 to 1.037), 155 less than the changed kernel. a1 22.6, o 46.9, a3 20.0, the three numbers of the expectation within 0.6. The total gave 155 of 200 us: c0 with a1 fell by 25 us, where 16 x 4.4 = 70 were counted and the nine middle periods alone gave 9 x 3.8 = 34, so the units at the stage's ends lost some of it again. This run gives the gathers an earlier place and a buffer of their own at once, and doesn't tell the two apart; against e5, whose attention steps have the same order, they are worth 3.8 us per batch in a1, 5.2 in a3 and nothing in o. A window in a3 of e5 and of this kernel:

```profile
3550.00:3820.00 270.00, 206.85 (x2409) 110.04 (x2408) 194.57 (x680) 108.82 (x250) 67.26 (x183) 0.88 0.20 51
```

and with the early gathers:

```profile
3650.00:3880.00 230.00, 194.58 (x2454) 110.47 (x2455) 203.29 (x719) 111.88 (x255) 76.48 (x204) 0.97 0.26 64
```

DVE goes from 72% to 88% busy and PE from 77% to 85%, at a clock of 0.97. What is left of the price of combine, 22.6 against 19.5 in a1 and 20.0 against 19.4 in a3, is about DVE's own 2.5 and 1.3 us.

**e14: e10 with e13.**

> Nothing is left out; e10 (x and f runs apart, t0's clamp and f0's inverse root on DVE) with the early gathers of e13. If those give a1 22, o 46.5 and a3 20.5 us per batch in place of 26.3, 46.8 and 25.2: 16 x (4.3 + 0.3 + 4.7) = 149 less than e10's 4197: 4050, 3% faster than the kernel before. If they don't, 4190.

4111.17 us, 0.988 (0.986 to 0.989): the first version that is faster than the kernel before, by 1.2%. a1, o and a3 take 22.5, 46.8 and 20.2 us per batch, as expected, but the total is 86 us less than e10's where 149 were counted: c0 with a1 gave 30 of 69 and c2 with a3 57 of 75. The periods came as expected; the units at a stage's start and end don't follow them.

**e15: e14, and the tiles' stores issued by POOL.**

```diff
-                    sp.dma_start(to, ybuf[:, lane, :, :]).then_inc(stored[lane].s, 16)
+                    pool.dma_start(to, ybuf[:, lane, :, :]).then_inc(stored[lane].s, 16)
```

> Nothing is left out; e14 with the stores of the tiles' results issued by POOL, which is idle in t0 to t2, in place of SP. SP spends 2.75 us per tile there: two look-ups of 0.78 and three issues of 0.38, 0.35 and 0.43, and a tile of t0 and t1 takes 2.78 in e10. Without the store it has 2.3: 0.45 less for 79 + 39 tiles, 53 us less than e14, if nothing else is next by then (PE needs 1.9 us per tile of t0 at full clock). If the landing of a store from POOL is later, only the end of each block sees it. 4000.

4090.26 us, 0.983 (0.982 to 0.985), 21 us less than e14 where 53 was expected. t0 with its table took 26 us less (2.4 us per tile), t1 no less. The window of this kernel in t1:

```profile
1800.00:1870.00 70.00, 69.83 (x443) 63.20 (x441) 32.20 (x75) 29.97 (x75) 17.61 (x25) 1.00 0.74 221
```

PE is busy 69.83 of 70 us at full clock: with SP's queue shortened, PE is the bound of t1 at the same 2.8 us per tile.

## Why the prediction was wrong

**The step that failed** is the one under f1 that builds a routing run from pieces: "the head of f1 with the shared experts' 4 chunks and lag adds 30 us to a unit of 40", over four lanes, so 18.5 us per batch, and its twin under f2, 77/4 = 19. Measured: 27.3 and 27.1. With the end of the run that is 448 us against 324 and 458 against 332, 250 of the 355 us (the tiles behind them gave 23 back). Dividing a unit's length by four lanes supposes that the lanes overlap freely; but every engine works through one fixed list for all four, and in the mixed order the waits of the lanes close into a loop. The order alone is worth 4.7 and 4.1 us per batch of it (e1, e5); a number in the planner's table moves the loop (e9), work added on its chain lengthens it (e4), and neither the clock (e3) nor POOL (e8, in x1,f1) does. The other half, 22.6 against 18.5 and 23.0 against 19, isn't taken apart. It may be that the units are longer than the pieces, which the prediction named as its weak point; but apart, f2 is held by POOL's queue and f1 by a chain over three engines (e1), and no run shows how long a unit is when it waits for no other lane.

**The second step** is under f0 ("3 us more per batch"), f1 ("20 of 22 at most") and f2: combine priced by its DVE instructions, the gathers hidden, 48 + 27, 35 and 35 us. Measured 123, 96 and 87. The instructions were priced rightly, 0.31 us each. What was missing is where they stand: at the change of unit on DVE's queue. In the changed kernel's order, leaving out the gathers or the additions gave back only 0 to 1.2 us per batch (e2, e9). The old order alone gave o its time back (46.8) and brought the gathers onto the loop of a1 and a3 (e5); order and early gathers together brought a1, o and a3 to 22.6, 46.9 and 20.0 (e13), near what the forecast had assumed. The prediction's sentence "hide behind 18 and 44 us" looked at how long POOL is busy, not at when a gather may start.

**The prices.** T is 1.26 us (0.98 and 0.28 to 0.30 between two), taken as 1.3. The groups of POOL's instructions in the changed kernel:

```profile
L2130 POOL DMA_INDIRECT work<-out_f,slots x256 | 251.8, 984 | 720.5 <-DMA out_f<-work 473.8 <-DVE x L1540 177.3 <-issue 68.5
L2116 POOL DMA_INDIRECT rows_f<-xn,slots x256 | 250.6, 979 | 354.0 <-DVE slots L1807 289.9 <-issue 63.7
```

A scatter lands 2.2 us after its issue, and POOL itself is free after 1.26, so the prediction's "if it only delays the landing" is the case, and rival 2 with T = 2.0 fell. The 2.0 us and more that the Trainium skill (DMA: Bandwidth & Descriptors, Anatomy of one DMA) gives for a DMA from GpSimd agree with that landing. (By the prediction's own terms this rival would have lost from T = 1.77 on, not from 1.85.) L is 0.78 us, taken as 0.95, and SP's issues are 0.38, 0.35 and 0.43, taken as 0.55; rival 3 fell with that, and rival 1 was right that look-ups are cheaper than forecast, but not down to 0.4, nor in the time. The read is 0.27 us of a look-up (median), less than half of the floor that the prediction cites for it; the rest is register instructions and the gaps between them.

**Tiles and barriers.** t0 was forecast at 300 us for a wrong reason: 3.8 us per tile by SP, measured 3.60, but held by the tile's own chain (e7), SP's turn being 2.75. t1: SP is the bound as forecast, at 2.81 in place of 3.8, with PE beside it. t2: 8.79 in place of 8.4 and PE full, as forecast. The wait between the last `place` and the first tile is 23 us, not 33. In x0,f0 POOL stands in the loop, but with 13.5 us of it, eight scatters and one inverse root, and not as a full queue of 18.2 (POOL is busy 59% there); the period is 21.3 and not 18.5. That the run still took 323 us against 324 forecast is luck: 16 x 2.8 = 45 us more in the period stood against as much less at its start and end, where a0's tail hides the first units. The 25 us by which the whole block came out under the forecast are the table's 10 and the tiles' 14.

**What to look for** was named in part: that 5 us more in each head is 20 us per block. The range was made from the width of the prices with 50 us for the heads and drains; the prices were the part that came out well, and the runs built from pieces missed by five times those 50 us.

## What to carry to other kernels

Where no engine is near full (70% at most in x1,f1), look for a loop of waits in the order; the time of such a stage can't be had by dividing a unit's latency by the number of lanes. Ask which wait, on whose list, lets the next lane go on. What is inserted at a change of unit (a gather, an addition) can cost several times its duration, as combine's 1.3 us did in o and a3 (5.3 and 4.4), unless its place in the order is chosen and its data is requested a unit earlier. And before concluding that an idea with less work is slower, take the loops apart: the same sparse plan was 7% slower in one order, 2.3% slower in another (e5), and 1.7% faster when the gathers, the clamp, f0's inverse root and the stores had moved too (e15).

## What was not expected of the hardware

- Filler matmuls in PE's idle time raise the granted clock (0.68 to 0.80 in x1,f1) and change nothing in the time of a loop that is made of hand-overs.
- An indirect DMA of 128 rows keeps POOL for 0.98 us whether it scatters or gathers, and 0.30 more pass until the next; an ordinary store from POOL shows 0.71.
- A 128x256 memset takes POOL 0.325 us, where the clamp of the same shape takes 1.14.
- A look-up of a table entry by SP costs 0.78 us, of which the read is 0.27; a second one in a row costs 0.54 more, and 0.87 behind a store. A DMA whose address is in a register is issued in 0.35 to 0.38 us, no slower than one with a fixed address (0.43).
